# A graph-attention layer on one core: both LayerNorms through ScalarE scale and shift, one GpSimd power for both

## The chip, the core and the metric

The kernel runs on one core of a Trainium2 chip. The core has four compute engines that this text names: TensorE (PE in the profile, with PEld for its weight loads), VectorE (DVE), ScalarE (ACT) and GpSimd (POOL); SyncE (SP) issues most of the transfers. Each engine works through its own list of instructions in order, and the engines meet through semaphores. The metric is the device time of one execution in microseconds.

## What is computed

Eight graphs of 1024 nodes with 128 features go through one layer. The nodes `x` are normalised and clipped at zero, a graph attention with 8 heads of 16 features follows, its result is normalised again with a gain and an offset, goes through ELU and is added to `x`:

```python
def _L0_gnn_ref(x, adj, edge_types, W, a1, a2, edge_emb, ln_gamma, ln_beta):
    Wh = (x @ W).reshape(Bx, Nx, H, HEAD_DIM)
    s1 = jnp.einsum('bnhd,d->bnh', Wh, a1)
    s2 = jnp.einsum('bnhd,d->bnh', Wh, a2)
    e = s1[:, :, None, :] + s2[:, None, :, :] + edge_emb[edge_types]
    e = jnp.where(e > 0, e, 0.2 * e)
    e = jnp.where((adj == 0)[..., None], jnp.float32(-1000000000.0), e)
    alpha = jax.nn.softmax(e, axis=2)
    h = jnp.einsum('bijh,bjhd->bihd', alpha, Wh).reshape(Bx, Nx, OUT_F)
    mu = jnp.mean(h, axis=-1, keepdims=True)
    var = jnp.mean(jnp.square(h - mu), axis=-1, keepdims=True)
    hn = (h - mu) * jax.lax.rsqrt(var + LN_EPS) * ln_gamma + ln_beta
    return jax.nn.elu(hn)
h = jnp.maximum(_layernorm(x, axis=-1), 0.0)
x = x + _L0_gnn_ref(h, adj, adj, ...)
```

The first norm is called the node norm here, the second the output norm.

## The kernel before

**Batches and slots.** One batch is one graph; batch `b` does the heads of graph `b`, beside them the front of graph `b+1` (transposed nodes, scores, values) and the end of graph `b-1` (sums, output norm, ELU), and the node norm of graph `b+2`. Every engine runs its own function `batch` over the heads `h` from 0 to 7; on VectorE one turn of this loop is called a slot. Batches 1 to 5 do all four jobs; batch 0 has no end of an earlier graph (`post` is false), batches 6 and 7 no node norm (`ahead` is false), batch 7 no next graph (`front` is false). Batches 1 to 4 are a loop on the chip, two graphs to a turn.

**Heads.** For each head, eight tiles of 128x1024 bytes say on which side of zero each score lies. ScalarE makes five or six of them (L603, `gen`), GpSimd three or two (L376), in batches 0 and 7 VectorE one (L687). Four heads have a buffer each, so a tile of head `h` waits until TensorE has done head `h-4`. VectorE masks a head's eight tiles in one step (L699, `mask_g`), once all of them are there; in slot `h` it masks head `h+1` and adds up the parts of head `h-1` (L703). TensorE multiplies the masked tiles with the nodes' values (L505), and in four of the heads the mask itself with them (L523), two node tiles at a time; VectorE takes those sums away (L709, L718) before TensorE may make the next.

**Node norm.** VectorE takes mean and variance of graph `b+2` in slot 3 (`ln_in`, L731 to L737). GpSimd (`ln_out`, after its tiles of head 6) raises the variance to -1/2 (`inverse_roots`, L364), negates the mean (L384) and applies both in eight steps of 128x128 (L390). At the end of the batch TensorE transposes the result (L448), ScalarE clips it (L608). Before the first batch the same is done for graphs 0 and 1, whose nodes are loaded into the one buffer `x_ln`, the second when the first has been read; VectorE's statistics of graph 1 stand ahead of the first scores (L744) in its list.

**Output norm.** VectorE takes the statistics in slot 1 (`out_stats`, L844 to L852), subtracts the mean and multiplies by gamma in slot 2, in eight steps with a tile's mean as a pointer (`out_norm`, L857); GpSimd's power (L364) comes after its tiles of head 4; VectorE multiplies by it and adds beta in slot 4 in eight more (`out_beta`, L865). ScalarE's exponential (L633) and two steps on VectorE (L871, L876) make the ELU and add `x_res`, the nodes loaded once more.

**Front.** In slot 4 VectorE takes the largest score from TensorE (L765) and makes exponents, ScalarE their exponentials into `bd` (L628); VectorE multiplies the values by them (L791) and copies them beside the values (L792), then splits the result into three parts (L800, L803).

**ScalarE's list.** ScalarE's other steps stand inside its tiles: `gen(b, p, h, between, at)` calls `between` ahead of tile `at` of head `h`, and all tiles of that head must be counted before VectorE's mask step of it:

```python
for j in range(dve_tiles(b)[h], T - pool_tiles(b)[h]):
    if between and j == at:
        between()
        settle(act)
    nc.scalar.activation(g8[:, h % NG, j, :], s1, ACT.Relu,
                         bias=bigs2[p][:, j, h:h + 1], scale=BIG, saturate=False).then_inc(gen_act, 1)
```

In the turn `h` of ScalarE's and GpSimd's `batch` it is the tiles of head `h+2` that are made, in turns 6 and 7 those of heads 0 and 1 of the next batch.

## Time and profile before

| | us |
|---|---|
| median of three runs | 566.3 (562.35, 566.3, 567.02) |
| the profiled execution | 564.48 |
| its span, first to last instruction | 562.5 |
| VectorE busy | 497.5 |
| TensorE busy (matmuls) | 414.6 |
| ScalarE busy | 404.3 |
| GpSimd busy | 400.4 |
| batches 1 to 5, from VectorE's second mask step of batch 1 to that of batch 6 | 328.94 |

The mean granted clock of TensorE was 0.878. A row of a timeline has its start, its length, engine, line of the code, operation, output and inputs with their shapes, and how many instructions alike stand in it; in brackets stands how long the engine was idle ahead of it, and what ended that. In a row of groups the mean length of one instruction follows the busy time. Busy time on GpSimd and VectorE includes the time in which an instruction that has started is held up by the other engine's.

### The profile page before, as it was taken

The page shows a single profiled execution, that of the slowest core. Times are in us where ns is not written, and L with a number is a line of the kernel's source. Part 1 is how long each engine was busy: PE and PEld are TensorE (multiplying, and loading weights), DVE is VectorE, ACT ScalarE, POOL GpSimd, SP SyncE. Part 2 cuts the span into 40 slices and gives each one's busy share as a digit, 9 for nine tenths or more (in the row PEclk, how much of TensorE's full clock was granted, in tenths as well). Part 3 has the DMA queues.
Part 4 walks back from the last instruction along what each step waited for, and adds up shares of the span by engine and source line. Part 5 has one row for each costly group of instructions (what it writes and reads, how often), then busy time and mean ns, then how long its engine had stood idle before and what let it go on. Part 6 is the DMA issues. An engine that isn't in the chain of part 4 may idle for free.

```text
span 562.5 us, 15658 instructions
## 1 busy us (share of the span) xinstructions
PE 414.6 (74%) x6544; PEld 391.4 (70%) x6544; DVE 497.5 (88%) x858; ACT 404.3 (72%) x419; POOL 400.4 (71%) x268
## 2 busy tenths in 40 slices
PE   0758997795969585895959959597768969772960
PEld 0436996695968585885958949586768869762960
DVE  2378976997999989899799989999899999999797
ACT  1396959893879939788397957989397978992300
POOL 5249888785779887665886878788776896996101
PEclk9977999696979879799878979799797989996995
DMA  6767508493132903239032760419222421200012
GB/s 87 191 230 74 208 20 184 45 207 96 66 125 104 164 38 114 79 106 195 7 113 76 186 119 12 151 60 198 77 77 76 153 76 65 90 1 0 2 40 75
DMA packets 14393, 56.05 MB, mean 100 GB/s; under 512 B 1584, under 2 KB 1968, under 8 KB 10224
## 3 DMA queue, kind: packets, MB, share of 16 engines
q1 hardware_dynamic: 12144, 46.62, 22.8%
q0 software_dynamic: 2176, 8.39, 14.8%
q8 instruction: 54, 0.88, 0.6%
q14 instruction: 19, 0.16, 0.1%
HBM read 75.71 MB, written 4.46 MB: 143 GB/s over the span
## 4 chain that ended last, share of the span: by engine, by line
DVE 53%; PE 21%; issue 15%; ACT 6%; DMA 2%; POOL 1%; DVEq 1%; ACTq 0%; POOLq 0%
PE mps L523 10%; DVE g L699 10%; DVE sumg L703 7%; PE acc L505 7%; DVE agg L857 6%; ACT g L603 6%; DVE agg L865 4%; DVE xp L800 3%; DVE xp L803 3%; DMA x_ln<-in_x_dram 2%; DVE xp L791 2%; DVE stats L731 2%; DVE stats L844 2%; DVE agg L837 2%; DVE num L819 1%
## 5 line engine op out<-in xcount | busy, mean ns | idle before, releaser
L376 POOL TENSOR_SCALAR g<-s1bc,bigs 128x1024 uint8<-128x1024 f32 x157 | 319.2, 2033 | 74.6 <-PE acc L505 62.2
L603 ACT ACTIVATE g<-s1bc,bigs 128x1024 fp8e4<-128x1024 f32 x332 | 348.9, 1134 | 15.9 <-issue 15.9
L505 PE MATMUL acc<-xp,g 128*128 128x102 bf16 x4096 | 207.8, 211 | 20.2 <-DVE xp L803 7.8
L505 PEld LDWEIGHTS acc<-xp,g 128*128 128x128 fp8e4 x4096 | 201.8, 98 | 22.9 <-issue 22.5
L523 PE MATMUL mps<-xp,mask 128*128 128x136 bf16 x1536 | 137.8, 260 | 88.3 <-DVE summ L718 84.3
L523 PEld LDWEIGHTS mps<-xp,mask 128*128 128x128 fp8e4 x1536 | 131.9, 112 | 90.4 <-issue 90.4
L699 DVE TENSOR_TENSOR g<-g,mask 128x2048 uint32<-128x2048 uint32 x64 | 148.2, 2316 | 11.8 <-ACT mask L623 4.6
L364 POOL TENSOR_TENSOR rs<-var,minus_half 128x8 f32<-128x8 f32 x16 | 35.5, 2216 | 65.7 <-DVE var L852 32.4
L703 DVE TENSOR_REDUCE sumg<-acc 128x272 f32<-128x816 f32 x64 | 63.7, 996 | 0.0
L628 ACT ACTIVATE bd<-expo 128x128 f32<-128x128 f32 x8 | 2.5, 310 | 58.1 <-DVE expo L781 58.1
L857 DVE SCALAR_TENSOR_TENSOR agg<-agg,mv,gam 128x128 f32<-128x128 f32 x64 | 37.3, 650 | 0.0
L865 DVE SCALAR_TENSOR_TENSOR agg<-agg,rs,bet 128x128 f32<-128x128 f32 x64 | 30.2, 540 | 0.1
L731 DVE BATCH_NORM_STATS2 stats<-x_ln 128x6 f32<-128x128 f32 x64 | 13.1, 273 | 18.2 <-DMA x_ln<-in_x_dram 18.2
L390 POOL TENSOR_SCALAR xn<-x_ln,neg_mean,rs 128x128 f32<-128x128 f32 x64 | 27.9, 449 | 1.4 <-issue 1.2
L608 ACT ACTIVATE hT<-fps 128x1024 f32<-128x1024 f32 x8 | 8.2, 1023 | 25.6 <-PE fps L448 25.6
L439 PEld LDWEIGHTS mps<-pack,adj 128*128 128x128 fp8e4 x512 | 14.2, 97 | 12.6 <-issue 12.1
L791 DVE TENSOR_TENSOR xp<-fps,bd 128x1024 f32<-128x1024 f32 x16 | 19.4, 1214 | 2.7 <-PE fps L492 2.7
L718 DVE SCALAR_TENSOR_TENSOR summ<-wsum,lone,mps 128x136 f32<-128x136 f32 x64 | 19.8, 350 | 0.9
L439 PE MATMUL mps<-pack,adj 128*128 128x32 bf16 x512 | 15.4, 177 | 6.3 <-DVE mask L725 6.3
L448 PE MATMUL fps<-ident,xn 128*128 128x128 f32 x64 | 10.2, 312 | 13.3 <-POOL xn L390 13.3
L800 DVE TENSOR_TENSOR xp<-xp 128x2176 f32<-128x2176 f32 x8 | 19.3, 2418 | 0.0
L803 DVE TENSOR_TENSOR xp<-xp 128x2176 f32<-128x2176 f32 x8 | 19.3, 2412 | 0.0
(75 smaller groups left out, 336.7 us busy)
## 6 DMA issues: line engine op xcount, KB each, us to landing
s1bc<-s_rows SPq DMA_DIRECT2D x32, 1024.0 KB, 5.8
adj<-in_adj_dram POOLq DMA_DIRECT2D x8, 1024.0 KB, 15.3
x_ln<-in_x_dram SPq DMA_DIRECT2D x8, 512.0 KB, 6.3
x_res<-in_x_dram SPq DMA_DIRECT2D x8, 512.0 KB, 3.8
out_dram<-x_res SPq DMA_DIRECT2D x7, 512.0 KB, 3.2
out_dram<-x_res SPq DMA_DIRECT2D x2, 256.0 KB, 2.0
s_rows<-sT SPq DMA_DIRECT2D x8, 32.0 KB
w_sb<-in_L_gnn_W_dram SPq DMA_DIRECT2D x1, 64.0 KB, 3.3
```

The lines of the kernel that those rows point to most:

```text
L364: pool.tensor_tensor(rs_[:, :], var_[:, :], minus_half[:, :], ALU.pow).then_inc(done, 1)
L376: pool.tensor_scalar(gu8[:, h % NG, j, :], s1bc[:, h, :], BIG, bigs2[p][:, j, h:h + 1], ALU.mult, ALU.add).then_inc(gen_pool, 1)
L505: last = nc.tensor.matmul(acc[h % 2][:, t, 0:CP].rearrange("p (a c) -> p a c", a=PARTS), g8[:, h % NG, j, t * P:(t + 1) * P], xp16[p][:, j ...
L523: last = nc.tensor.matmul(mps[:, c, 0:H * V].rearrange("p (h c) -> p h c", h=H), mask8[p][:, j, t * P:(t + 1) * P], xp16[p][:, j, :, a, V: ...
L603: nc.scalar.activation(g8[:, h % NG, j, :], s1, ACT.Relu, bias=bigs2[p][:, j, h:h + 1], scale=BIG, saturate=False).then_inc(gen_act, 1)
L699: v.tensor_tensor(g[:, h % NG, :, :], g[:, h % NG, :, :], mask[p][:, :, :], ALU.bitwise_and).then_inc(g_done, 1)
L703: v.tensor_reduce(sumg[p][:, :, h, :], acc[h % 2][:, :, 0:CP].rearrange("p t (a c) -> p t c a", a=PARTS), axis=AX.X, op=ALU.add).then_inc( ...
L791: v.tensor_tensor(q[:, :, c * V:c * V + DH], wh, f.broadcast_to([P, T * H, DH]), ALU.mult).then_inc(values_done, 1)
L800: v.tensor_tensor(w[1], w[0], up[0], ALU.subtract).then_inc(rest1, 1)
L803: v.tensor_tensor(w[2], w[1], up[1], ALU.subtract).then_inc(xp_done, 1)
L857: v.scalar_tensor_tensor(agg[:, t, :], agg[:, t, :], mv2[:, t, 0:1], gam[:, :], ALU.subtract, ALU.mult).then_inc(p_gam, 1)
L865: v.scalar_tensor_tensor(agg[:, t, :], agg[:, t, :], rs2[:, t:t + 1], bet[:, :], ALU.mult, ALU.add).then_inc(p_z, 1)
```

## The change

- Both norms become `scale * x + shift` on ScalarE, with scale = (variance)^-1/2 and shift = -mean * scale, eight steps of 128x128 each: `unit_in` for the nodes (inside the tiles of head 0 of the next batch), `unit_out` for the output (inside the tiles of head 5, ahead of its fifth tile). GpSimd's eight steps (L390), its negation (L384) and VectorE's sixteen (L857, L865) go.
- One power on GpSimd serves both norms: `var`, `rs`, `mv` and the new `shift` have two halves, 0 for nodes and 1 for output. It stands where the output norm's power stood, after the tiles of head 4, and waits for both variances. For that `ln_in` moves from slot 3 to slot 2. VectorE makes both shifts in one step (`shifts`) in slot 3, ahead of TensorE's sums.
- Gamma and beta are applied by VectorE to the whole tile of 128x1024, one step each, in slot 4 (`affine`), after `unit_out`. In the tail this is done by halves.
- Graph 1's nodes are loaded into `x_res` at the start, ahead of the constants `a12`; its statistics and `unit_in(1)` read them there. `x_ln` takes graph 2 when graph 0 has been read; the load of `x_res` for graph 0 waits for `unit_in(1)`.
- The exponentials go straight into the value tile `xp` (`factor`), and the two copies of L792 go. `thr` is made only where VectorE makes tiles, after `bigs2`, which has a semaphore of its own.

VectorE in the middle of a batch, before: the mask step of head 3 (first row) to the output norm's last row of steps; `agg` is the output, `stats`, `mv` and `var` belong to a norm, `lone`, `summ` and `smax` to TensorE's sums.

```order
L699 TENSOR_TENSOR g<-g,mask 128x2048
...
L751 TENSOR_SCALAR bigs<-sn 128x64
L857 SCALAR_TENSOR_TENSOR agg<-agg,mv,gam 128x128 x8
...
L699 TENSOR_TENSOR g<-g,mask 128x2048
...
L731 BN_STATS stats<-x_ln 128x6 x8
...
L709 TENSOR_SCALAR lone<-mps 128x2
...
L699 TENSOR_TENSOR g<-g,mask 128x2048
...
L865 SCALAR_TENSOR_TENSOR agg<-agg,rs,bet 128x128 x8
```

And now, from the variance of the node norm, which has come into slot 2:

```order
L762 TENSOR_SCALAR var<-mv 128x8
...
L721 TENSOR_TENSOR g<-g,mask 128x2048
...
L725 TENSOR_REDUCE sumg<-acc 128x8x34
L767 SCALAR_TENSOR_TENSOR shift<-mv,rs 128x16
...
L740 SCALAR_TENSOR_TENSOR summ<-wsum,lone,mps 128x136 x2
L793 TENSOR_SCALAR smax_diag<-ident,smax 8x8
...
L721 TENSOR_TENSOR g<-g,mask 128x2048
...
L891 TENSOR_TENSOR agg<-agg,gam 128x1024
L893 TENSOR_TENSOR agg<-agg,bet 128x1024
```

The first L721 masks head 4, the second head 5; between shift and the second stand only the short steps for TensorE's sums.

ScalarE at the same place, before, from the second mask half (`mask<-mps`) through the tiles of heads 4, 5 and 6:

```order
L623 ACTIVATE mask<-mps 128x1024
L603 ACTIVATE g<-s1bc,bigs 128x1024 x2
...
L603 ACTIVATE g<-s1bc,bigs 128x1024 x6
...
L603 ACTIVATE g<-s1bc,bigs 128x1024 x4
...
L628 ACTIVATE bd<-expo 128x128
```

and now:

```order
L619 ACTIVATE mask<-mps 128x1024
L599 ACTIVATE g<-s1bc,bigs 128x1024 x2
...
L599 ACTIVATE g<-s1bc,bigs 128x1024 x4
...
L643 ACTIVATE agg<-agg,shift,rs 128x128 x8
L599 ACTIVATE g<-s1bc,bigs 128x1024 x2
...
L599 ACTIVATE g<-s1bc,bigs 128x1024 x4
...
L624 ACTIVATE xp<-expo 128x2x64
```

The eight steps on `agg` stand between the fourth and the fifth of head 5's six tiles.

The diff, without declarations and counts of semaphores that follow from the rest:

```diff
--- before.py
+++ after.py
...
 def _(sp):
     sp.dma_start(x_ln[:, :, :].rearrange("p (k r) f -> p k r f", k=K), nodes(x[0, :, :])).then_inc(x_ln_ld, 16)
     sp.dma_start(w_sb[:, :], W).then_inc(const_ld, 16)
+    sp.dma_start(tiles(x_res[:, :, :]), nodes(x[1, :, :])).then_inc(x_second_ld, 16)
...
-    def load_x_ln(n):
-        sp.wait_ge(ln_done, n)
+    def load_x_ln(n, left=None):
+        sp.wait_ge(ln_done, n if left is None else left)
         sp.dma_start(tiles(x_ln[:, :, :]), nodes(graph(x, n))).then_inc(x_ln_ld, 16)
...
     def load_x_res(n):
-        if not is_zero(n):
+        if is_zero(n):
+            sp.wait_ge(ln_done, 2)
+        else:
             sp.wait_ge(out_st, n * 16)
         sp.dma_start(tiles(x_res[:, :, :]), nodes(graph(x, n))).then_inc(x_res_ld, 16)
...
-    load_x_ln(1)
+    load_x_ln(2, 1)
     scores_out(0, 0)
     for t_, v in ((gam, gamma), (bet, beta)):
         sp.dma_start(t_[:, :], v.rearrange("(a d) -> a d", a=1).broadcast_to([P, F])).then_inc(affine_ld, 16)
-    load_x_ln(2)
...
-    def inverse_roots(n, var_done, var_, rs_, done):
-        pool.wait_ge(var_done, n + 1)
-        pool.tensor_tensor(rs_[:, :], var_[:, :], minus_half[:, :], ALU.pow).then_inc(done, 1)
+    def inverse_roots(which):
+
+        width = T * (which.stop - which.start)
+        pool.tensor_tensor(rs[:, which, :].rearrange("p a t -> p (a t)"), var[:, which, :].rearrange("p a t -> p (a t)"),
+                           minus_half[:, 0:width], ALU.pow).then_inc(roots_done, 1)
...
-    def ln_out(n):
-        inverse_roots(n, ln_var, var, rs, ln_rs)
-        pool.tensor_scalar(neg_mean[:, :], mv[:, :, 0], -1.0, None, ALU.mult).then_inc(ln_neg, 1)
-        pool.wait_ge(ln_rs, n + 1)
-        pool.wait_ge(ln_neg, n + 1)
-        if n:
-            pool.wait_ge(hT_ps, n)
-        for t in range(T):
-            last = pool.tensor_scalar(xn[:, t, :], x_ln[:, t, :], neg_mean[:, t:t + 1], rs[:, t:t + 1],
-                                      ALU.add, ALU.mult)
-        last.then_inc(ln_done, 1)
-
-    ln_out(0)
-    ln_out(1)
+    for n in range(2):
+        pool.wait_ge(ln_var, n + 1)
+        inverse_roots(slice(n, n + 1))
...
-                inverse_roots(b - 1, p_var, var2, rs2, p_rs)
-            if h == 4 and ahead:
-                ln_out(b + 2)
+            if h == 2:
+                if ahead:
+                    pool.wait_ge(ln_var, b + 3)
+                if post:
+                    pool.wait_ge(p_var, b)
+                inverse_roots(slice(0 if ahead else 1, 2 if post else 1))
...
-    inverse_roots(Bn - 1, p_var, var2, rs2, p_rs)
+    pool.wait_ge(p_var, Bn)
+    inverse_roots(slice(1, 2))
...
     def exps(n, p):
         act.wait_ge(expo_step, (n + 1) * 4)
-        nc.scalar.activation(bd[:, :, :, :], expo[:, 0:2, :, :], ACT.Exp).then_inc(exp_done, 1)
+        nc.scalar.activation(factor[p], expo[:, 0:2, :, :], ACT.Exp).then_inc(exp_done, 1)
         nc.scalar.activation(rho[p][:, :, :], expo[:, 2, :, :], ACT.Exp).then_inc(exp_done, 1)
...
+    def unit_in(n):
+
+        act.wait_ge(shift_done, n + 1)
+        if not is_zero(n):
+            act.wait_ge(hT_ps, n)
+        settle(act)
+        source, half = (x_res, 1) if isinstance(n, int) and n == 1 else (x_ln, 0)
+        for t in range(T):
+            last = nc.scalar.activation(xn[:, t, :], source[:, t, :], ACT.Identity, bias=shift[:, half, t:t + 1],
+                                        scale=rs[:, half, t:t + 1])
+        last.then_inc(ln_done, 1)
+
+    def unit_out(n):
+        act.wait_ge(shift_done, n + 4)
+        settle(act)
+        for t in range(T):
+            nc.scalar.activation(agg[:, t, :], agg[:, t, :], ACT.Identity, bias=shift[:, 1, t:t + 1],
+                                 scale=rs[:, 1, t:t + 1]).then_inc(p_unit, 1)
...
     act.wait_ge(ws_done, 1)
     for h in range(2):
         nc.scalar.activation(w_rep[:, h, :], w_s[:, h:h + 1].broadcast_to([P, P]), ACT.Copy).then_inc(w_rep_done, 1)
+    unit_in(0)
...
-    gen(0, 0, 1)
+    gen(0, 0, 1, lambda: unit_in(1), 2)
...
+            if post and h == 3:
+                step = lambda: unit_out(b - 1)
+                at = 4
...
+            if ahead and post and h == 6:
+                step = lambda: unit_in(b + 2)
             if front and not post and h in (6, 7):
-                step = lambda: mask_out(b + 1, 1 - p, h - 6)
+                step = lambda: (mask_out(b + 1, 1 - p, h - 6), unit_in(b + 2) if h == 6 else None)
...
+    unit_out(Bn - 1)
...
-    def ln_in(n):
-        dve.wait_ge(x_ln_ld, (n + 1) * 16)
+    def ln_in(n, source=x_ln, half=0):
+        if half:
+            dve.wait_ge(x_second_ld, 16)
+        else:
+            dve.wait_ge(x_ln_ld, 16 if is_zero(n) else n * 16)
         for t in range(T):
...
-        v.tensor_scalar(var[:, :], mv[:, :, 1], EPS, None, ALU.add).then_inc(ln_var, 1)
+        v.tensor_scalar(var[:, half, :], mv[:, half, :, 1], EPS, None, ALU.add).then_inc(ln_var, 1)
+
+    def shifts(n, which):
+
+        dve.wait_ge(roots_done, n + 1)
+        v.scalar_tensor_tensor(shift[:, which, :], mv[:, which, :, 0], -1.0, rs[:, which, :], ALU.mult,
+                               ALU.mult).then_inc(shift_done, 1)
...
-        v.tensor_scalar(thr[p][:, :, :], sn[:, :, H:2 * H], -1.0, None, ALU.mult).then_inc(thr_done, 1)
-        v.tensor_scalar(bigs2[p][:, :, :], sn[:, :, H:2 * H], BIG, None, ALU.mult).then_inc(thr_done, 1)
+        v.tensor_scalar(bigs2[p][:, :, :], sn[:, :, H:2 * H], BIG, None, ALU.mult).then_inc(bigs2_done, 1)
+        if any(dve_tiles(n)):
+            v.tensor_scalar(thr[p][:, :, :], sn[:, :, H:2 * H], -1.0, None, ALU.mult).then_inc(thr_done, 1)
...
         for c in range(2):
-            f = bd[:, c, :, :].rearrange("p t (h a) -> p (t h) a", a=1)
+            f = q[:, :, c * V + DH:(c + 1) * V]
             v.tensor_tensor(q[:, :, c * V:c * V + DH], wh, f.broadcast_to([P, T * H, DH]), ALU.mult).then_inc(values_done, 1)
-            v.tensor_copy(q[:, :, c * V + DH:(c + 1) * V], f).then_inc(values_done, 1)
...
-    def out_norm(n):
-
-        for t in range(T):
-            v.scalar_tensor_tensor(agg[:, t, :], agg[:, t, :], mv2[:, t, 0:1], gam[:, :], ALU.subtract,
-                                   ALU.mult).then_inc(p_gam, 1)
-
-    def out_beta(n):
-        dve.wait_ge(p_rs, n + 1)
+        v.tensor_scalar(var[:, 1, :], mv[:, 1, :, 1], EPS, None, ALU.add).then_inc(p_var, 1)
+
+    def affine(n, t=slice(0, T), k=0):
+
+        dve.wait_ge(p_unit, n * T + t.stop)
         dve.wait_ge(bet_done, 1)
-        dve.wait_ge(p_gam, (n + 1) * T)
-        for t in range(T):
-            v.scalar_tensor_tensor(agg[:, t, :], agg[:, t, :], rs2[:, t:t + 1], bet[:, :], ALU.mult,
-                                   ALU.add).then_inc(p_z, 1)
+        w = t.stop - t.start
+        g_, b_ = (a[:, :].rearrange("p (a f) -> p a f", a=1).broadcast_to([P, w, F]) for a in (gam, bet))
+        v.tensor_tensor(agg[:, t, :], agg[:, t, :], g_, ALU.mult).then_inc(p_gam, 1)
+        dve.wait_ge(p_gam, n + 1 + k)
+        v.tensor_tensor(agg[:, t, :], agg[:, t, :], b_, ALU.add).then_inc(p_z, 1)
...
-        dve.wait_ge(p_z, (n + 1) * T)
         dve.wait_ge(x_res_ld, (n + 1) * 16)
         for i, t in enumerate([slice(k * R, (k + 1) * R) for k in range(K)]):
+            dve.wait_ge(p_z, n + 1 + i)
...
-    ln_in(1)
+    shifts(0, slice(0, 1))
+    ln_in(1, x_res, 1)
+    shifts(1, slice(1, 2))
...
             if h == 2:
                 if front:
                     keep_scores(b + 1, 1 - p)
-                if post:
-                    out_norm(b - 1)
-            if h == 3 and ahead:
-                ln_in(b + 2)
+                if ahead:
+                    ln_in(b + 2)
+            if h == 3:
+                shifts(b + 2, slice(0 if ahead else 1, 2 if post else 1))
...
             if h == 4 and post:
-                out_beta(b - 1)
+                affine(b - 1)
...
-    out_norm(Bn - 1)
-    out_beta(Bn - 1)
+    shifts(Bn + 2, slice(1, 2))
+    for k in range(K):
+        affine(Bn - 1, slice(k * R, (k + 1) * R), k)
     out_elu(Bn - 1)
```

## Rows read from the trace of the kernel before

**Rows 1.** Page, part 1: busy us (share of the span) xinstructions of each engine.

```profile
PE 414.6 (74%) x6544; PEld 391.4 (70%) x6544; DVE 497.5 (88%) x858; ACT 404.3 (72%) x419; POOL 400.4 (71%) x268
```

**Rows 2.** Busy time by stretch: PE, PEld, DVE, ACT, POOL; clock; DMA.

```profile
101.76:430.70 328.94, 256.04 (x4052) 244.31 (x4053) 307.98 (x522) 256.15 (x263) 252.11 (x159) 0.87 0.41 105
...
300.74:365.86 65.12, 50.94 (x824) 48.61 (x821) 61.84 (x106) 51.38 (x53) 52.13 (x32) 0.90 0.40 103
...
430.70:489.87 59.17, 51.31 (x875) 48.85 (x873) 56.91 (x89) 51.99 (x54) 49.38 (x21) 0.97 0.24 87
...
489.87:552.80 62.93, 39.13 (x679) 38.41 (x676) 58.01 (x105) 25.52 (x25) 26.49 (x14) 0.88 0.06 23
```

**Rows 3.** Timeline of VectorE in batch 4, slots 2 to 4.

```profile
320.73 5.35 DVE L857 SCALAR_TENSOR_TENSOR agg<-agg,mv,gam 128x128 f32<-128x128 f32 x8
...
326.00 2.28 DVE L699 TENSOR_TENSOR g<-g,mask 128x2048 uint32<-128x2048 uint32 x1
...
329.12 1.63 DVE L731 BATCH_NORM_STATS2 stats<-x_ln 128x6 f32<-128x128 f32 x8
...
331.69 0.16 DVE L709 TENSOR_SCALAR lone<-mps 128x2 f32<-128x2 f32 x1
...
332.63 2.27 DVE L699 TENSOR_TENSOR g<-g,mask 128x2048 uint32<-128x2048 uint32 x1
...
338.16 0.17 DVE L765 COPY m_bc<-fps 128x8 f32<-128x8 f32 x1 [2.34 <-PE fps L487]
...
340.65 4.87 DVE L865 SCALAR_TENSOR_TENSOR agg<-agg,rs,bet 128x128 f32<-128x128 f32 x8
```

**Rows 4.** Timeline of GpSimd in batch 4: the two powers.

```profile
316.78 3.82 POOL L364 TENSOR_TENSOR rs<-var,minus_half 128x8 f32<-128x8 f32 x1 [0.95 <-DVE var L852]
...
331.84 1.64 POOL L364 TENSOR_TENSOR rs<-var,minus_half 128x8 f32<-128x8 f32 x1 [2.57 <-DVE var L737]
```

**Rows 5.** Timeline of ScalarE in batch 4.

```profile
304.29 0.31 ACT L612 ACTIVATE hsum_rep<-hsum 128x128 f32<-128x128 f32 x1
...
304.50 5.29 ACT L603 ACTIVATE g<-s1bc,bigs 128x1024 fp8e4<-128x1024 f32 x5
...
318.65 12.56 ACT L603 ACTIVATE g<-s1bc,bigs 128x1024 fp8e4<-128x1024 f32 x12
...
340.05 0.31 ACT L628 ACTIVATE bd<-expo 128x128 f32<-128x128 f32 x1 [8.83 <-DVE expo L781]
```

**Rows 6.** Groups by line and shape, whole run: busy us, mean ns, idle before.

```profile
L603 ACT ACTIVATE g<-s1bc,bigs 128x1024 fp8e4<-128x1024 f32 x332 | 348.9, 1134 | 15.9 <-issue 15.9
...
L623 ACT ACTIVATE mask<-mps 128x1024 uint32<-128x1024 f32 x14 | 14.0, 1003 | 0.0
...
L837 DVE TENSOR_TENSOR agg<-num,rden 128x1024 f32<-128x1024 f32 x7 | 12.5, 1790 | 0.2
```

**Rows 7.** Timeline of all engines at the start.

```profile
9.24 0.24 POOL L384 TENSOR_SCALAR neg_mean<-mv 128x8 f32<-128x8 f32 x1
...
9.66 3.46 POOL L390 TENSOR_SCALAR xn<-x_ln,neg_mean,rs 128x128 f32<-128x128 f32 x8 [0.18 <-POOL neg_mean L384]
...
21.46 0.47 PE L476 MATMUL fps<-w_sb,hsum_rep 128*128 128x128 f32 x2
...
21.64 1.64 DVE L731 BATCH_NORM_STATS2 stats<-x_ln 128x6 f32<-128x128 f32 x8 [13.48 <-DMA x_ln<-in_x_dram]
...
24.20 0.23 DVE L744 TENSOR_TENSOR sn<-fps,edge 128x64 f32<-128x64 f32 x1
```

**Rows 8.** Timeline of VectorE at the end of batch 0.

```profile
95.60 2.98 DVE L699 TENSOR_TENSOR g<-g,mask 128x2048 uint32<-128x2048 uint32 x1 [4.62 <-ACT mask L623]
```

**Rows 9.** Timeline of VectorE in batch 7 and after the last head.

```profile
511.03 4.56 DVE L857 SCALAR_TENSOR_TENSOR agg<-agg,mv,gam 128x128 f32<-128x128 f32 x8
...
552.72 2.18 DVE L857 SCALAR_TENSOR_TENSOR agg<-agg,mv,gam 128x128 f32<-128x128 f32 x8
```

**Rows 10.** Timeline of GpSimd after the last head.

```profile
552.89 1.66 POOL L364 TENSOR_TENSOR rs<-var,minus_half 128x8 f32<-128x8 f32 x1 [25.21 <-DVE var L852]
```

44 lines of the change are left out of this document (21 added, 23 removed).

## The prediction

> **What bounds the kernel now.** I read the page's busy shares first, then the time cut into stretches, then the timelines of single engines inside one batch. VectorE is the busiest engine, 88% of the span [rows 1]. The stretches say more: batches 1 to 5 take 328.94 us, 65.8 each, and in batch 4, taken as the pattern, VectorE is busy 61.84 of 65.12 us while ScalarE has 51.38, GpSimd 52.13 and TensorE 50.94 [rows 2]. So in the middle of the kernel the period is VectorE's own work plus its few waits; the reader is to see one such wait, 2.34 us at L765 for a matmul [rows 3], and that ScalarE idles 8.83 us at one place [rows 5]. The start, batch 6, batch 7 and the tail have other limits and get terms of their own.
>
> **Middle batches: what goes.** The change takes two rows of eight small steps off VectorE: L857 from 320.73 to the next step at 326.00, 5.27 us, and L865 from 340.65, some 4.8 us to its end and the next step [rows 3]. That is 0.6 to 0.66 us for one 128x128 step; the same eight take 2.18, 0.27 each, after the last head, where GpSimd has been idle for 25 us [rows 9, 10]. More than half of what is removed is thus time spent beside GpSimd's work, not arithmetic. The copies behind L791 and the scaling at L750 go too; I count them at nothing.
>
> **What is added on VectorE.** One step for the shift (0.3, as the other small steps) and two whole-tile multiplications and additions of 128x1024. Bounds: half of the 2.28 of a 128x2048 step that loses nothing to GpSimd [rows 3], 1.15, and the 1.79 mean of L837 [rows 6], which does. The second one stands behind a wait on the first, as L837 stands behind L835, so I take 1.15 + 1.45 = 2.6. VectorE's own balance for a batch: 5.3 + 4.8 - 2.6 - 0.3 = 7.2 us less.
>
> **The new wait.** What was one step on GpSimd beside VectorE becomes a relay: variance on VectorE (slot 2), power on GpSimd, shift on VectorE (slot 3), eight ScalarE steps in the middle of the tiles of head 5, then two more tiles, and only then can VectorE mask head 5, the first thing of slot 4. In the order shown above, VectorE has 0.94 us of work between its shift and that mask (331.69 to 332.63 [rows 3]). Walked from the moment T when the variance of the node norm is there:
> - Power. The mask step of head 4 starts at T as well. Before, the power that met this situation took 3.82, against 1.64 where VectorE left it alone [rows 4]: it waits for the 2.28 to end. The new power has 16 elements a partition where it had 8. Bounds: no dearer (1.64), twice as dear (3.3). A GpSimd step on the same 8 elements that only multiplies takes 0.24 [rows 7], so nearly all of the 1.64 looks like work per element; I take 3.06. Power done: T + 5.35.
> - Shift: T + 5.65.
> - Eight ScalarE steps on 128x128 with scale and bias from the tile. No such row exists. Below: a 128x128 step without pointers is followed by the next 0.21 later (304.29 to 304.50 [rows 5]). A pointer adds 0.13 to a step (1134 against 1003 ns [rows 6]); two of them on the whole 0.31 of the step with no overlap make 0.57. I take 0.42, twice the pointer's price on a little less than the step's length. Eight: 3.36, T + 9.0 (range 1.7 to 4.6).
> - Two g tiles at 1.05 (12.56 for 12 [rows 5]): T + 11.1. Range T + 8 to T + 12.6.
>
> Without the wait VectorE would reach that mask at T + 4.4: 6.63 for slot 3 as it was (326.00 to 332.63), less the 2.57 of the variance that moved a slot ahead (329.12 to 331.69), plus the shift [rows 3]. So the relay costs 6.7. In exchange the 2.34 wait at L765 goes, because the matmul it waited for starts when slot 3 ends and has then 5 us more. Period: 65.1 - 7.2 - 2.3 + 6.7 = 62.3.
>
> Does ScalarE keep up? 51.38 plus sixteen steps at 0.42 is 58.1, under 62.3, and the 8.8 idle us of [rows 5] are where it did its waiting. The node norm's eight steps, in the tiles of the next batch's head 0, are hidden by that. GpSimd loses eight steps, one multiplication and one power, 5 to 7 us; it now waits for the variance with head 5's tiles behind it, but does them in the 5 us in which VectorE stands. The load of the next nodes is released by ScalarE's last step instead of GpSimd's, later in the batch, but still three slots ahead of its reader; in SyncE's queue only the store of the previous graph and the next load of x_res stand behind it, and their readers are as far off. If that cover were gone, each load would show with the 13.48 us of [rows 7] once per batch. Writing the exponentials straight into xp is the same 128 elements a partition (0.31 [rows 5]) and costs nothing I can see; L791 reads them there. The walk gives 62.3; from the mean of 65.8, which holds some waits that batch 4 has not, I take 3.4 a batch: five times, -17.
>
> **The other stretches.**
> - Start: VectorE stands 13.48 us for the second graph's nodes, and the scores queue behind their statistics until 24.20, though TensorE had them at 21.93 [rows 7]. With the nodes loaded early that wait goes, but the chain to TensorE's scores grows by the shift and by small constants that land behind 512 KB, against ScalarE's 3.36 for GpSimd's 3.46 and 0.42 [rows 7]: about +1. Net -1.3, not -13.
> - Batch 0: its end waits for ScalarE (4.62 us at 95.60 [rows 8]), which gets eight more steps ahead of that: +3.4, and some +0.5 for the power in slot 2.
> - Batch 6 (59.17): no node norm; VectorE loses 7 us of work, but ScalarE, with 51.99 and now 3.4 more [rows 2], paces it: +0.5.
> - Batch 7: L857's 4.56 us [rows 9] leave the path to TensorE's next sums; part comes back at head 5: -4.
> - Tail: normalising was 2.18 beside a power of 1.66 [rows 9, 10]; now power 1.7, shift 0.3, four ScalarE steps 1.8, and the halves of gamma and beta behind them. Worked through to the last store: +2.6.
>
> **Sum.** The profiled execution took 564.5 (span 562.5 and 2 around it), 1.8 under the median of 566.3. -1.3 + 3.9 - 17 + 0.5 - 4 + 2.6 = -15.3, so 549; I give 548, since what was counted at nothing can only help.
>
> **A rule against the change.** The Trainium skill, "ScalarE: Activation LUTs", section Rules for kernel authors, says to use VectorE, not ScalarE, for multiplying and adding. Undisturbed, rows and rule agree: 0.27 on VectorE against 0.31 on ScalarE without any pointer. In the loop VectorE pays 0.6 to 0.66, so the rule would decide only if ScalarE became the bound, the third rival. The same page, section What ACT_TABLE_LOAD costs, gives 93 ns for a pointer operand and the same for the overlap; an estimate from it is 0.39 a step, and the period would be 62.0.
>
> **Rivals.**
> - The relay is short: the power costs no more for 16 elements and the ScalarE steps 0.3. Mask at T + 8.8, period 60, five batches -29: 537. For it: the power of 3.82 fits under the work of slot 3. Against: 0.24 for a plain step.
> - No change: the tiles that GpSimd did beside the removed steps now stand in front of VectorE's large ones, which lose 0.64 each as L837 does (1.79 against 1.15). Five such hits a batch give a period of 65.5 and, with the 1.7 of the other terms, 565; three give 558: I put it at 562. For it: more than half of the removed time was such loss. Against: the new wait of 6.7 us gives GpSimd free time for five tiles.
> - Slower: ScalarE becomes the bound. From 0.9 a step on, 51.4 + 16 x 0.9 = 65.8 is the whole old period; at 1.0, five batches cost +1.6 each, batch 0 and the tail some 5 more each: 564.5 + 8 + 1.7 + 10 = 584. Against: no 128x128 row is over 0.31. A change of function table between the new function and the others would act alike, but the changed order holds a single table load.
>
> **Chances.** Forecast (542 to 557) 0.58, short relay 0.21, no change 0.13, slower 0.08. About 1% is what a measurement of this kernel can tell from no change. Faster by over 1%: the forecast and the short relay, 0.79; within: 0.13; slower: 0.08. The range runs from the short relay's time to the near side of no change, 536 to 560.
>
> **What would show it.** Right: VectorE idle 5 to 7 us a batch before the mask of head 5, released by ScalarE; no wait at L765's successor; power near 3 undisturbed; periods of 61 to 63. Wrong: a period over 64, ScalarE steps over 0.6, or a batch 0 that ends no later.

## The result, and the profile after

The changed kernel takes 546.3 us (median of 4 runs, 544.58 to 551.7) against 565.2 in the same comparison: a ratio of 0.9686, 95% interval 0.9602 to 0.977. The forecast was 548.0 with a range of 536 to 560. The profiled execution is the slowest of the four (551.7, span 549.9; the other spans are 542.8 to 545.8), so the terms below add up to 12.6 us, the difference of the two profiled spans, while the medians differ by 18.9. In the table of the experiments the medians are of all executions, and the ratios leave out three slow ones, over 1.5% longer than the fastest of their kernel, among them the profiled executions of e9 and e11.

Page, part 1, of the kernel after (busy us, share of the span, instructions):

```profile
PE 416.1 (76%) x6544; PEld 391.8 (71%) x6544; DVE 459.1 (83%) x737; ACT 453.1 (82%) x547; POOL 364.0 (66%) x191
```

Beside [rows 1], VectorE has 38 us less and 121 instructions fewer, ScalarE 49 us more, GpSimd 36 us less. ScalarE took on more busy time than VectorE gave up, and the kernel is still faster: ScalarE had the room.

Busy time by stretch of the kernel after (from, to, length; PE, PEld, DVE, ACT, POOL; clock, DMA share, GB/s): batches 1 to 5, batch 4, batch 6, batch 7 to the last variance, the tail.

```profile
102.14:418.44 316.30, 255.33 (x4048) 242.91 (x4049) 278.14 (x442) 285.25 (x344) 236.16 (x108) 0.89 0.42 111
293.51:356.17 62.66, 51.19 (x830) 48.79 (x828) 55.21 (x89) 57.48 (x70) 48.72 (x22) 0.89 0.42 108
418.44:477.27 58.83, 50.33 (x836) 47.98 (x834) 53.51 (x74) 57.30 (x64) 43.77 (x21) 0.94 0.24 86
477.27:538.15 60.88, 42.95 (x722) 42.17 (x719) 55.70 (x91) 28.39 (x33) 25.11 (x13) 0.87 0.07 25
538.15:549.90 11.75, 0.00 (x0) 0.00 (x0) 5.52 (x9) 4.39 (x10) 1.64 (x1) 0.50 0.12 45
```

Against [rows 2]: the five middle batches take 316.30 where they took 328.94; batch 4 takes 62.66 where it took 65.12, and in it VectorE's work falls from 61.84 to 55.21. VectorE now stands some 7 us in this batch. The next views show where.

Timeline of VectorE of the kernel after, batch 4, slots 2 to 4 (start, us, what, idle before and what ended it); it answers to [rows 3]:

```profile
315.86 0.17 DVE L762 TENSOR_SCALAR var<-mv 128x8 f32<-128x8 f32 x1
316.12 2.29 DVE L721 TENSOR_TENSOR g<-g,mask 128x2048 uint32<-128x2048 uint32 x1
...
321.24 0.18 DVE L767 SCALAR_TENSOR_TENSOR shift<-mv,rs 128x16 f32<-128x16 f32 x1 [1.91 <-POOL rs L366]
...
326.93 2.49 DVE L721 TENSOR_TENSOR g<-g,mask 128x2048 uint32<-128x2048 uint32 x1 [4.48 <-ACT g L599]
...
330.26 0.15 DVE L797 COPY m_bc<-fps 128x8 f32<-128x8 f32 x1
...
330.84 0.92 DVE L812 TENSOR_SCALAR expo<-expo 128x64 f32<-128x64 f32 x1
...
332.49 1.50 DVE L891 TENSOR_TENSOR agg<-agg,gam 128x1024 f32<-128x1024 f32 x1
334.02 2.02 DVE L893 TENSOR_TENSOR agg<-agg,bet 128x1024 f32<-128x1024 f32 x1
335.97 2.28 DVE L721 TENSOR_TENSOR g<-g,mask 128x2048 uint32<-128x2048 uint32 x1
```

Timelines of GpSimd and of ScalarE of the kernel after, same place; they answer to [rows 4] and [rows 5]:

```profile
316.12 5.08 POOL L366 TENSOR_TENSOR rs<-var,minus_half 128x16 f32<-128x16 f32 x1 [7.54 <-DVE var L762]
```

```profile
321.54 3.19 ACT L643 ACTIVATE agg<-agg,shift,rs 128x128 f32<-128x128 f32 x8 [4.23 <-DVE shift L767]
324.63 6.33 ACT L599 ACTIVATE g<-s1bc,bigs 128x1024 fp8e4<-128x1024 f32 x6
```

This is the relay, to be read across the three engines. The variance ends and the mask step of head 4 starts at T = 316.12. GpSimd starts its power then and ends it at 321.20. VectorE has waited 1.91 us for it and computes the shift at 321.24. ScalarE has waited 4.23 us for that and does its eight steps from 321.54; its tiles follow at 324.63, and VectorE's mask of head 5 waits 4.48 us for them. The wait for the matmul in front of L765 is gone: its successor L797 has no bracket.

Timeline of all engines of the kernel after at the start, answering to [rows 7]:

```profile
10.30 1.64 DVE L756 BATCH_NORM_STATS2 stats<-x_res 128x6 f32<-128x128 f32 x8
...
20.49 2.25 PE L469 MATMUL fps<-w_s,hT 128*128 128x16 f32 x16
...
23.17 0.23 DVE L775 TENSOR_TENSOR sn<-fps,edge 128x64 f32<-128x64 f32 x1 [8.32 <-PE fps L472]
```

The statistics of the second graph run at 10.30, where they stood for a transfer until 21.64; the scores now wait for TensorE and start 1.0 us earlier.

End of batch 0 of the kernel after, VectorE's timeline, answering to [rows 8]:

```profile
96.62 2.34 DVE L721 TENSOR_TENSOR g<-g,mask 128x2048 uint32<-128x2048 uint32 x1 [7.66 <-ACT mask L619]
```

The tail of the kernel after, all engines, answering to [rows 9, 10]:

```profile
538.20 1.64 POOL L366 TENSOR_TENSOR rs<-var,minus_half 128x8 f32<-128x8 f32 x1 [28.49 <-DVE var L883]
539.86 0.17 DVE L767 SCALAR_TENSOR_TENSOR shift<-mv,rs 128x8 f32<-128x8 f32 x1 [1.75 <-POOL rs L366]
540.15 3.18 ACT L643 ACTIVATE agg<-agg,shift,rs 128x128 f32<-128x128 f32 x8 [20.07 <-DVE shift L767]
541.83 0.69 DVE L891 TENSOR_TENSOR agg<-agg,gam 128x512 f32<-128x512 f32 x1 [1.80 <-ACT agg L643]
```

Here the relay lies open: power, shift and half of ScalarE's steps, 3.6 us from 538.20 to 541.83, where before eight steps on VectorE stood beside the power.

### The profile page after: what moved, and what is told of

It is laid out like the page before. It is cut to its first block, busy times and chain, and to the rows that moved or that the text cites. A ratio compares the mean times of both kernels' runs of the same rounds, so it can differ in the third digit from the quotient of the medians.

```text
span 549.9 us, 15617 instructions
## 1 busy us (share of the span) xinstructions
PE 416.1 (76%) x6544; PEld 391.8 (71%) x6544; DVE 459.1 (83%) x737; ACT 453.1 (82%) x547; POOL 364.0 (66%) x191
## 4 chain that ended last, share of the span: by engine, by line
DVE 35%; issue 29%; ACT 15%; PE 12%; POOL 7%; DVEq 1%; POOLq 0%; ACTq 0%
ACT g L599 9%; DVE g L721 7%; DVE sumg L725 6%; POOL rs L366 5%; PE acc L501 4%; PE mps L519 4%; ACT agg L643 3%; DVE xp L831 3%; DVE xp L834 3%; DVE xp L823 2%; DVE agg L891 2%; DVE agg L868 2%; DVE stats L875 2%; POOL g L379 1%; DVE x_res L898 1%
## 5 line engine op out<-in xcount | busy, mean ns | idle before, releaser
L721 DVE TENSOR_TENSOR g<-g,mask 128x2048 uint32<-128x2048 uint32 x64 | 149.8, 2341 | 42.6 <-ACT g L599 33.9
L366 POOL TENSOR_TENSOR rs<-var,minus_half 128x8 f32<-128x8 f32 (+1 forms) x11 | 37.7, 3425 | 78.9 <-DVE var L762 44.8
L643 ACT ACTIVATE agg<-agg,shift,rs 128x128 f32<-128x128 f32 x64 | 25.5, 480 | 52.9 <-DVE shift L767 52.9
L635 ACT ACTIVATE xn<-x_ln,shift,rs 128x128 f32<-128x128 f32 x56 | 22.2, 480 | 1.7 <-DVE shift L767 1.7
L823 DVE TENSOR_TENSOR xp<-fps,xp 128x1024 f32<-128x1024 f32 x16 | 18.7, 1210 | 1.4 <-PE fps L488 1.4
L444 PEld LDWEIGHTS fps<-ident,xn 128*128 128x128 f32 x64 | 8.3, 162 | 13.9 <-issue 13.8
L488 PE MATMUL fps<-w_sb,hT 128*128 128x128 f32 x128 | 16.2, 280 | 1.2 <-DVE m_bc L797 1.2
L469 PEld LDWEIGHTS fps<-w_s,hT 128*128 128x128 f32 x128 | 15.2, 195 | 1.7 <-issue 1.7
L859 DVE TENSOR_TENSOR num<-num,summ 128x1088 f32<-128x1088 f32 (+3 forms) x10 | 15.2, 1525 | 1.0
```

The lines of the kernel that those rows point to most:

```text
L366: pool.tensor_tensor(rs[:, which, :].rearrange("p a t -> p (a t)"), var[:, which, :].rearrange("p a t -> p (a t)"), minus_half[:, 0:width] ...
L643: nc.scalar.activation(agg[:, t, :], agg[:, t, :], ACT.Identity, bias=shift[:, 1, t:t + 1], scale=rs[:, 1, t:t + 1]).then_inc(p_unit, 1)
L721: v.tensor_tensor(g[:, h % NG, :, :], g[:, h % NG, :, :], mask[p][:, :, :], ALU.bitwise_and).then_inc(g_done, 1)
L823: v.tensor_tensor(q[:, :, c * V:c * V + DH], wh, f.broadcast_to([P, T * H, DH]), ALU.mult).then_inc(values_done, 1)
```

## The experiments

The theory was that two things decide: the price of small VectorE steps beside GpSimd's tiles (what was removed), and the length of the relay (what was added). The rivals were that the steps' price belongs to the steps, and that ScalarE's or GpSimd's load decides and not the relay. All times in us.

| run | against | median (range) | ratio to before, 95% interval |
|---|---|---|---|
| e1 out steps later | after | 538.5 (537.55 to 539.96) | 0.9524, 0.9483 to 0.9564 |
| e2 and shift later | e1 | 535.1 (533.47 to 537.85) | 0.9466, 0.942 to 0.9513 |
| e3 small gamma and beta | after | 578.8 (574.54 to 579.67) | 1.0219, 1.0168 to 1.0271 |
| e4 no GpSimd tiles | before | 512.5 (one run) | none |
| e5 power later | e2 | 531.9 (526.78 to 532.87) | 0.9415, 0.9359 to 0.9472 |
| e6 two powers | after | 541.0 (540.37 to 541.17) | 0.9593, 0.9553 to 0.9633 |
| e7 node norm on GpSimd | after | 550.9 (550.21 to 556.35) | 0.9792, 0.9734 to 0.985 |
| e8 start undone | after | 555.2 (554.47 to 556.24) | 0.9848, 0.9805 to 0.9891 |
| e9 after again | after | 548.9 (545.42 to 554.77) | 0.9695, 0.9657 to 0.9732 |
| e10 node step later in batch 0 | e5 | 525.0 (520.77 to 525.77) | 0.9281, 0.9244 to 0.9319 |
| e11 last graph as before | e10 | 521.3 (517.99 to 526.96) | 0.9217, 0.9173 to 0.9261 |

### e1: the relay made harmless at its end

```diff
-                    if post and h == 3:
-                        step = lambda: unit_out(b - 1)
-                        at = 4
-                    if front and h == 4:
-                        step = lambda: exps(b + 1, 1 - p)
+                    if h == 4:
+                        step = lambda: (unit_out(b - 1) if post else None, exps(b + 1, 1 - p) if front else None)
                         at = 4
```

> Of the changed kernel only this: ScalarE's eight output steps stand in the tiles of head 6, ahead of the exponentials, and no longer in those of head 5. Relay theory: the 4.48 us that VectorE stands before the mask of head 5 go, since ScalarE has made head 5's tiles by T + 5 and VectorE comes there at T + 6 (T: the variance of the node norm). The matmul for the largest score, 5.6 us on TensorE from T + 6.2, is then late again by about 3 us at VectorE's copy of it (L797 before, L765 in the kernel before). Period of batches 1 to 5 from 62.7 to 61 to 61.5 us, whole kernel 6 to 9 us faster than the changed one. Rival (the wait at head 5 is only cover): all of it comes back at the copy, period unchanged, no difference. Rival (ScalarE is the bound): the wait moves to the mask of head 6 or 7, period unchanged.

538.5, 7.8 less than the kernel after; in the traces the five middle batches take 307.8 against 316.3. VectorE's timeline of e1 in batch 4:

```profile
314.76 0.17 DVE L764 SCALAR_TENSOR_TENSOR shift<-mv,rs 128x16 f32<-128x16 f32 x1 [1.91 <-POOL rs L366]
...
317.20 2.29 DVE L718 TENSOR_TENSOR g<-g,mask 128x2048 uint32<-128x2048 uint32 x1 [1.23 <-POOL g L379]
...
321.90 0.17 DVE L794 COPY m_bc<-fps 128x8 f32<-128x8 f32 x1 [1.49 <-PE fps L483]
```

The same work in another order on ScalarE alone takes 3.2 off the wait of 4.48 and gives 1.5 back at L794, the wait that the change had removed. The relay, not ScalarE's load, sets the wait at head 5.

### e2 and e5: the relay taken out from under VectorE's shift, then from under GpSimd's tiles

```diff
-                    if h == 3:
-                        shifts(b + 2, slice(0 if ahead else 1, 2 if post else 1))
...
                         max_diagonal(b + 1)
+                    if h == 3:
+                        shifts(b + 2, slice(0 if ahead else 1, 2 if post else 1))
```

> As the run before, and VectorE makes the shift after the steps for TensorE's sums in slot 3, not ahead of them. Relay theory: the sums are taken at T + 4 instead of T + 6, so TensorE's next sums and the largest score come 2 us earlier; the wait for the power shrinks from 1.9 to about 1 us; VectorE masks head 5 at T + 5.5 (10.8 in the changed kernel) and waits 1 to 2 us for the largest score. Period 59 to 60 us, 13 to 18 us faster than the changed kernel as a whole. Rival (cover): VectorE's wait for the largest score takes all, period 62 or more. Rival (ScalarE is the bound, 58 us of work a batch): waits appear at the masks of heads 6, 7 or 0 and the period stays over 61.

535.1, 11.2 below the kernel after: a miss, the expectation began at 13. GpSimd's and VectorE's timelines of e2 show what was late next:

```profile
306.41 5.08 POOL L366 TENSOR_TENSOR rs<-var,minus_half 128x16 f32<-128x16 f32 x1 [6.33 <-DVE var L759]
```

```profile
313.96 2.29 DVE L718 TENSOR_TENSOR g<-g,mask 128x2048 uint32<-128x2048 uint32 x1 [2.26 <-POOL g L379]
```

GpSimd stands 6.33 us for the variance with head 5's tiles queued behind its power, and the mask waits for these tiles. e5 moves the power behind them:

```diff
-                    if h == 2:
+                    if h == 3:
                         if ahead:
                             pool.wait_ge(ln_var, b + 3)
```

> The second run (output steps in head 6's tiles, shift behind TensorE's sums), and GpSimd's power stands after its two tiles of head 5, not ahead of them. In the second run VectorE waited 2.26 us a batch before the mask of head 5, released by GpSimd, which had stood idle 6.3 us ahead of the power with those two tiles behind it. Theory (the one power holds up the tiles queued behind it): the 2.26 go; 1 to 1.7 of them come back as the wait for the largest score, whose matmuls end 10 us after T. Period from 60.4 on the mean to 59 to 60, 3 to 6 us off the 535.1 of the second run. Rival (GpSimd has no time to spare, its tiles only arrive late elsewhere): period unchanged, waits released by GpSimd at other masks.

531.9, 3.2 less. In its trace the middle batches take 58.2 to 60.2 where e2's took 59.4 to 61.4, 7.6 in five, and VectorE's only regular wait in them is 0.98 in front of the shift. Its mask step of slot 0 in batch 0 comes 6.0 later than e2's (49.52 against 43.55), which hides most of that in the profiled execution; the last section comes back to it.

### e3 and e4: whose is the price of small steps?

e3 does gamma and beta in sixteen steps of 128x128 without pointers, on the kernel after:

```diff
-                v.tensor_tensor(agg[:, t, :], agg[:, t, :], g_, ALU.mult).then_inc(p_gam, 1)
+                for u in range(t.start, t.stop):
+                    last = v.tensor_tensor(agg[:, u, :], agg[:, u, :], gam[:, :], ALU.mult)
+                last.then_inc(p_gam, 1)
```

(and the same for beta).

> Of the changed kernel only this: gamma and beta are applied in eight steps of 128x128 each, sixteen as in the kernel before, without a pointer operand. Collision theory (most of what a small step took was standing behind GpSimd's tiles): the sixteen take 8 to 10 us a batch in place of 3.5, about 0.55 each in the middle of the kernel and 0.27 in the tail; period up by 4.5 to 6 us, the whole time back to that of the kernel before or above it (565 to 575 us). Rival (the small steps were slow because of their pointer operands): 0.27 each, 4.3 us, period up by 1, whole time 549 to 552 us. Rival (a new wait covers it): no difference.

578.8: 32.5 more than the kernel after, and slower than the kernel before. Of VectorE's groups in e3 over the whole run, these are the two:

```profile
L896 DVE TENSOR_TENSOR agg<-agg,bet 128x128 f32<-128x128 f32 x64 | 23.7, 438 | 0.3
L892 DVE TENSOR_TENSOR agg<-agg,gam 128x128 f32<-128x128 f32 x64 | 22.9, 426 | 1.8 <-ACT agg L643 1.8
```

In batch 4 the sixteen steps take 7.0 against the 3.5 of the two large ones, less than expected, and the middle batches take 67.3 on the mean against 63.3. A step takes 0.44 there, not the 0.27 of the rival with the pointers, but also not the 0.6 to 0.66 of the steps before; what makes this rest, the pointers or the place in the batch, is not shown. The two traces differ by 22.8 in span, and the rest of the 32.5 lies in executions that have no trace.

e4 is the kernel before with GpSimd's g tiles left out (they are zeroed once at the start), and the waits for them:

```diff
-                for j in range(T - pool_tiles(b)[h], T):
-                    pool.tensor_scalar(gu8[:, h % NG, j, :], s1bc[:, h, :], BIG, bigs2[p][:, j, h:h + 1],
-                                       ALU.mult, ALU.add).then_inc(gen_pool, 1)
```

> The kernel before, in which GpSimd makes none of its tiles (two or three of eight in each head are left at zero from the start, so the output is not that of the layer); GpSimd still does the powers and the node norm. ScalarE's tiles are as many as before. Collision theory: the sixteen small output steps fall to 0.27 us each, L837 from 1.79 to 1.15 to 1.2 us, and the period from 65.8 to about 56 to 58 us. Rival (they are slow by themselves): 0.6 to 0.66 as before, L837 at 1.79, period above 62.

512.5, and the middle batches take 57.4 on the mean, as expected. Groups of VectorE's steps by shape over the whole run of e4 (count, busy us, mean ns, idle before); L850 and L858 are the eight-step rows that [rows 3] shows as L857 and L865, L830 the large step that [rows 6] shows as L837:

```profile
L858 DVE SCALAR_TENSOR_TENSOR agg<-agg,rs,bet 128x128 f32<-128x128 f32 x64 | 17.5, 347 | 0.1
L850 DVE SCALAR_TENSOR_TENSOR agg<-agg,mv,gam 128x128 f32<-128x128 f32 x64 | 17.5, 345 | 0.0
...
L830 DVE TENSOR_TENSOR agg<-num,rden 128x1024 f32<-128x1024 f32 x7 | 8.6, 1226 | 0.2
```

17.5 us for 64 is 0.27 a step, the 0.27 that the kernel before shows only after its last head. The large step falls from 1.79 to 1.23. With the tiles gone the loss is gone, so the loss was GpSimd's company and not the steps' arithmetic. The Trainium skill, "SBUF — State Buffer", section SBUF: two separate sides, says that a VectorE operation with two SBUF inputs and a GpSimd operation that reads SBUF exclude each other for a whole instruction. These groups agree as far as they go: the loss goes with the tiles, but how long one instruction holds up the other they do not show.

### e6: two short powers in place of one that waits for the later variance

```diff
...
-                        inverse_roots(slice(0 if ahead else 1, 2 if post else 1))
+                    if h == 2 and post:
+                        pool.wait_ge(p_var, b)
+                        inverse_roots(slice(1, 2), roots_out)
+                    if h == 4 and ahead:
+                        pool.wait_ge(ln_var, b + 3)
+                        inverse_roots(slice(0, 1))
```

(with a shift for each.)

> Of the changed kernel only this: two powers of eight elements again, the output's where the one power stands, waiting for the output's variance alone, the node's after GpSimd's tiles of head 6; two shifts, the output's in slot 3, the node's in slot 5. Theory (the relay is paid because the output norm waits for the node norm's variance a slot later): the output's shift finds its power done, ScalarE reaches the output steps without standing, VectorE masks head 5 at T + 8.6 in place of T + 10.8, the 1.91 wait at the shift is gone; period down by about 2 us, 534 to 539 us as a whole. Rival (the second power costs as much as it frees, 1.64 us of GpSimd and its hold on VectorE): 543 to 548 us, as the changed kernel.

541.0, 5.3 less than the kernel after and between the two expectations. GpSimd's and VectorE's timelines of e6:

```profile
302.92 3.81 POOL L368 TENSOR_TENSOR rs<-var,minus_half 128x8 f32<-128x8 f32 x1 [0.95 <-DVE var L891]
...
314.81 1.64 POOL L368 TENSOR_TENSOR rs<-var,minus_half 128x8 f32<-128x8 f32 x1
```

```profile
319.04 2.29 DVE L723 TENSOR_TENSOR g<-g,mask 128x2048 uint32<-128x2048 uint32 x1 [4.29 <-ACT g L601]
```

The first power is early and nobody waits for it any more (no 1.91). The mask of head 5 still waits 4.29: the shift stands in slot 3 behind VectorE's sums, so ScalarE begins its steps only 1.3 earlier, counted from the mask of head 4. The joint power is one part of the relay's price; where the shift stands is another. In the traces the five middle batches take 305.7 against 316.3, the 2.1 a batch that the theory expected, and the rival that a second power costs as much as it frees falls there. The medians differ by only half of that.

### e7: the node norm's eight steps back on GpSimd

```diff
+                    if h == 4 and ahead:
+                        pool.wait_ge(shift_done, b + 3)
+                        pool.wait_ge(hT_ps, b + 2)
+                        for t in range(T):
+                            last = pool.tensor_scalar(xn[:, t, :], x_ln[:, t, :], rs[:, 0, t:t + 1], shift[:, 0, t:t + 1],
+                                                      ALU.mult, ALU.add)
...
```

(and ScalarE's unit_in of the batches is left out.)

> Of the changed kernel only this: from graph 2 on, the node norm's eight steps are GpSimd's again (scale and shift, after its tiles of head 6), not ScalarE's. ScalarE has 3.2 us a batch less, GpSimd 3.5 more. Theory (ScalarE is not the bound in the middle batches, so moving the node norm there neither gains nor costs; in batch 0, whose end waits for ScalarE, it costs): periods of batches 1 to 5 within 0.5 us of the changed kernel's, batch 0 about 3 us shorter, whole time 541 to 546 us. Rival (the node norm's move is where the gain comes from, through GpSimd's freed time): period up by 2 us or more, 556 us or above.

550.9, 4.6 more than the kernel after; neither number was hit. GpSimd's and VectorE's timelines of e7:

```profile
325.04 9.54 POOL L412 TENSOR_SCALAR xn<-x_ln,rs,shift 128x128 f32<-128x128 f32 x8
334.68 27.32 POOL L379 TENSOR_SCALAR g<-s1bc,bigs 128x1024 uint8<-128x1024 f32 x10
```

```profile
362.13 2.29 DVE L726 TENSOR_TENSOR g<-g,mask 128x2048 uint32<-128x2048 uint32 x1 [1.12 <-POOL g L379]
```

The eight steps take GpSimd 9.54 us there (3.46 at the start of the kernel before, [rows 7]); it then works without a break, and VectorE waits for it at the masks of heads 1 and 2. Against the trace of the kernel after, the five middle batches cost 1.9 more in all (under 0.4 each, within the theory's 0.5) and batch 6 costs 1.7 more, while batch 0 is 3.5 shorter: without these steps on ScalarE its wait is 3.97 where it was 7.66. So the two traces come out nearly level (spans 548.9 and 549.9). The 4.6 of the medians lies in executions without a trace, and what moving this work to ScalarE was worth as a whole is not shown.

### e8 and e9: the start, and the kernel after once more

e8 loads graph 1's nodes into x_ln as before, behind graph 0's node norm:

```diff
...
-            load_x_ln(2, 1)
+            load_x_ln(1)
...
-                ln_in(1, x_res, 1)
+                ln_in(1, x_ln, 1)
```

> Of the changed kernel only this: graph 1's nodes are loaded into x_ln behind graph 0's again, and x_res is loaded for graph 0 without a wait. Theory (the load that was waited for 13.48 us hid most of another chain): VectorE's first scores at about 25 us (23.17 in the changed kernel, 24.20 in the kernel before), the first batch's second mask step 2 to 3 us later than 43.9, the whole 2 to 3 us above the changed kernel. Rival (the wait was on the path in full): 10 us or more above. Rival (hidden anyway): no difference at that step.

555.2, 8.9 more than the kernel after, where 2 to 3 were expected. Timeline of all engines of e8 at the start:

```profile
19.57 3.60 PE L467 MATMUL fps<-w_s,hT 128*128 128x16 f32 x16
21.12 1.65 DVE L751 BATCH_NORM_STATS2 stats<-x_ln 128x6 f32<-128x128 f32 x8 [11.66 <-DMA x_ln<-in_x_dram]
...
25.51 0.17 DVE L762 SCALAR_TENSOR_TENSOR shift<-mv,rs 128x8 f32<-128x8 f32 x1 [1.75 <-POOL rs L364]
25.60 0.23 DVE L770 TENSOR_TENSOR sn<-fps,edge 128x64 f32<-128x64 f32 x1
```

The wait for the transfer is back, and now the power and the shift of graph 1 stand ahead of the scores too: they start at 25.60, 2.4 later than in the kernel after. The mask step of slot 0 in batch 0 is 4.5 later (48.45 against 43.93), and everything behind it runs as in the kernel after (its middle batches are 62.3 to 64.2), so the two traces differ by 4.2 in span. But the same sixteen matmuls of the scores took 3.60 here and 2.25 there, and that is not the edit: it is in e9's trace too.

> The changed kernel once more, unaltered, for a second trace of it: its first profiled execution (span 549.9 us) was the slowest of its runs, the others had spans of 542.8 to 545.8. Both theories expect a median of 544 to 548. If the middle batches themselves run shorter in other executions (theory A), a trace with a span of 543 to 545 shows batches 1 to 5 at 62.0 or less each, 4 to 6 us less than the 316.3 of the first trace; if it is the start or the tail that varies (theory B), the five batches come to 315 to 317 again and the first masking step or the last stretch differs by 4 to 6.

548.9 for the unaltered kernel. The profiled execution (span 553.0) was again the longest of its six. Its five middle batches come to 316.4 again, and its mask step of slot 0 is 3.8 later than in the first trace (47.73), with no edit at all: theory B's sign, though on the side of a longer execution. So of e8's 4.5 at the start only 0.7 (against e9's trace) to 2.4 (at the scores) can be put down to the load, and where the executions without a trace win their 4 to 7 us against the traced ones stays open.

### e10 and e11: a version that beats both

e10 is e5 with the node step of batch 0 behind the second mask half:

```diff
-                        step = lambda: (mask_out(b + 1, 1 - p, h - 6), unit_in(b + 2) if h == 6 else None)
+                        step = lambda: (mask_out(b + 1, 1 - p, h - 6), unit_in(b + 2) if h == 7 else None)
```

> The kernel of e5 (531.9 us) with the node step of graph 2 in batch 0 moved from ahead of the second mask half on ScalarE to behind it. Theory: in batch 0 VectorE waits 6.9 us for that mask half, 3.2 of which are the eight node steps ahead of it, so the wait falls to about 3.7 and the kernel to 528.5 to 530. Rival: TensorE's transposes of graph 2 stand behind these steps and ScalarE's tiles of batch 1 move back by the same 3.2, so that the masking of head 1 of batch 1 waits instead and the time stays at 531 to 533.

525.0, 6.9 less than e5. VectorE's timeline of e10 at the end of batch 0:

```profile
92.94 2.58 DVE L718 TENSOR_TENSOR g<-g,mask 128x2048 uint32<-128x2048 uint32 x1 [3.78 <-ACT mask L619]
```

6.86 became 3.78, and batch 0 fell from 58.84 to 55.17. That is the edit's 3.7; 1.4 of it came back in batches 1 to 5, 0.8 of that in slot 0 of batch 1 (8.72 against 7.87), a part of what the rival said. The two traces differ by more, 8.0 in span, because e5's has the late start and e10's the early one (49.52 and 43.53 to the mask step of slot 0). How much of the 6.9 between the medians is the edit's is not shown.

e11 does the last graph as the kernel before did, on VectorE with pointers:

```diff
+                        last = v.scalar_tensor_tensor(agg[:, t, :], agg[:, t, :], mv[:, 1, t, 0:1], gam[:, :], ALU.subtract,
+                                                      ALU.mult)
...
+                        last = v.scalar_tensor_tensor(agg[:, t, :], agg[:, t, :], rs[:, 1, t:t + 1], bet[:, :], ALU.mult,
+                                                      ALU.add)
```

> The kernel of e10 with the last graph's LayerNorm as in the kernel before: sixteen steps of 128x128 on VectorE with the mean and the root as pointers, the first eight of them beside GpSimd's power, and no ScalarE step there. Theory: with GpSimd free of tiles such a step took 0.27 us, so from the variance on the tail goes from 11.75 us to 9.7, and the kernel 1.5 to 2.5 us below that of e10. Rival: the steps cost what they cost beside the tiles (0.65), and the kernel is 2 us or more above e10.

521.3, 3.7 less than e10. Timeline of all engines of e11 in the tail, and its batch 4 by stretch:

```profile
515.77 2.18 DVE L894 SCALAR_TENSOR_TENSOR agg<-agg,mv,gam 128x128 f32<-128x128 f32 x8
515.95 1.66 POOL L366 TENSOR_TENSOR rs<-var,minus_half 128x8 f32<-128x8 f32 x1 [25.42 <-DVE var L879]
517.87 2.18 DVE L901 SCALAR_TENSOR_TENSOR agg<-agg,rs,bet 128x128 f32<-128x128 f32 x8
```

```profile
282.73:340.90 58.17, 51.36 (x822) 49.10 (x820) 56.12 (x89) 57.32 (x70) 52.84 (x22) 0.91 0.44 115
```

The steps cost 0.27 here, as expected with GpSimd free, and the stretch from the variance to the end falls from 11.8, in e10 as in the kernel after, to 9.3; that is 2.4 of the 3.7. As a whole e11's trace is 2.5 longer than e10's, because its start is the late one (6.3 later to the mask step of slot 0 in batch 0). In the middle VectorE (56.12) and ScalarE (57.32 of 58.17) are now both full. This version is 7.8% under the kernel before.

## Why the prediction was right or wrong, step by step

**The mechanism held, with its places.** Counted from T, the forecast had power, shift, end of ScalarE's steps and mask at 5.35, 5.65, 9.0 and 11.1; the trace has 5.08, 5.30, 8.51 and 10.81. The wait that replaced the removed work was put at 6.7 a batch; 1.91 and 4.48 make 6.39, though the forecast's mark of being right had all of it before the mask of head 5, and 1.91 stand before the shift. The matmul's 2.34 went. e1 shows that it was the relay: an edit of ScalarE's order alone gave 7.8 us.

**Power.** 3.06 taken; 5.08 less the mask step's 2.29 leaves 2.79. Twice the elements cost 1.15 more, where twice the price would have been 1.64 more.

**ScalarE's step.** 0.42 taken. Eight take 3.19 of which the last one's own length is 0.48, so they follow each other by 0.387. The Trainium skill, "ScalarE: Activation LUTs", section What ACT_TABLE_LOAD costs, led to an estimate of 0.39, and the trace agrees. The rule of the Trainium skill against the change ("ScalarE: Activation LUTs", section Rules for kernel authors: multiply and add on VectorE, not on ScalarE) did not decide in this kernel: in batch 4 ScalarE is busy 57.48 of 62.66. In e11 it is busy 57.32 of 58.17, so that no room is left there.

**Gamma and beta: the term that was mis-sized.** 1.15 + 1.45 = 2.6 forecast, 1.50 + 2.02 = 3.5 measured. The step of the forecast that failed is that the first of them would lose nothing to GpSimd and the second only half of what L837 loses [rows 6]. VectorE's groups of the kernel after, by shape:

```profile
L893 DVE TENSOR_TENSOR agg<-agg,bet 128x1024 f32<-128x1024 f32 x7 | 12.6, 1794 | 0.2
...
L891 DVE TENSOR_TENSOR agg<-agg,gam 128x1024 f32<-128x1024 f32 x7 | 10.2, 1460 | 0.0
```

On the mean the second takes the whole 1.79 of L837 and the first 1.46. The lower bound of 1.15 was low too: without GpSimd's tiles a step of this size took 1.23 (e4). VectorE's work in batch 4 fell by 6.6 and not by 7.2.

**Middle batches: -17 forecast, -12.6 in the trace.** Two steps failed. The walk for batch 4 was good (62.3 against 62.66), but 3.4 a batch was taken where the walk itself gave 2.8, on the argument that the other batches hold waits that batch 4 has not. Only batch 2 had a large one: it gained 4.9, of which 2.5 come from a wait of 2.62 at its end for which the trace names no engine. Batches 4 and 5 gained 2.5. Batches 1 and 3 gained only 1.3. There the sum had put at nothing that a loss beside GpSimd's tiles can move to a step that the change does not touch. Slot 0 adds two parts of the sums in one step (L828 before, L859 after). VectorE's timeline of the kernel before in batch 3:

```profile
241.00 1.29 DVE L828 TENSOR_TENSOR num<-num,summ 128x1088 f32<-128x1088 f32 x1
```

and of the kernel after in batch 3:

```profile
235.13 1.94 DVE L859 TENSOR_TENSOR num<-num,summ 128x1088 f32<-128x1088 f32 x1
```

In the kernel before, this step took 1.29 in batches 1 and 3 and 1.94 in batches 2 and 4; in the kernel after it takes 1.94 to 2.02 in these four. Without GpSimd's tiles (e4) it takes 1.29 on the mean. In batch 1 GpSimd's next tile began 0.3 after this step in the kernel before and begins 0.4 ahead of it in the kernel after. That is 0.7 of the 1.1 by which batches 1 and 3 gained less than batch 4; slots 2 and 4, with 0.2 each, are the rest. It is the rival called "no change" in small: some of the removed steps' loss moved to a large step in GpSimd's way. By the forecast's own mark (a period over 64 is wrong) batches 1 and 3 with 64.2 and 64.3 count against it.

**Start.** -1.3 forecast, -2.3 to the mask step of slot 0. The size is not shown: in the second trace of the same kernel (e9) this step comes at 47.73, 1.5 later than in the kernel before. That the 13.48 us wait is worth little, because TensorE's scores come next, held.

**Batch 0.** +3.9 forecast, +2.7 measured. The cause was named: the wait grew from 4.62 to 7.66, and e10 took 3.1 off it in e5's order by moving the eight steps alone. The 0.5 for the power did not show.

**Batch 6, batch 7, tail.** +0.5 forecast for batch 6 and -0.3 measured: ScalarE's work rose there from 51.99 to 57.30 and the batch did not follow, since ScalarE had been idle for 7 us of it. -4 for batch 7 and -2.0: head 5 of that batch too waits for the relay (2.54 at its mask), more than "part comes back" allowed. +2.6 for the tail and +2.0.

**The sum.** -2.3 + 2.7 - 12.6 - 0.3 - 2.0 + 2.0 = -12.5 against -15.3 forecast: 551.7 by the trace. The median, 546.3, lies on the other side of the forecast, 548. That the total came out close is in part luck, two errors against each other: the terms promised 2.8 too much for the traced execution, and the other executions are 4 to 7 shorter than the traced one, for a reason that no run here shows.

**The other rivals.** The short relay fell: its mask at T + 8.8 would have needed a power that costs no more for 16 elements. ScalarE as the bound fell in the kernel after, and e1 excludes it there.

## What to carry to other kernels

Before small steps are moved off an engine, look whether the same steps cost less where their neighbour is idle: here 0.27 against 0.66, and then expect part of that loss to move to another step that comes to stand beside the neighbour (here 1.29 to 1.94). When a step becomes a relay over three engines, walk it from the instant at which its input is there, engine by engine, and ask at every hop what is queued behind the waiting instruction; e1, e2 and e5 took 14 us out of this kernel only by changing where each hop stands. A power that serves two users is as late as the later one.

## What the runs showed of the hardware

The tempo of TensorE's fp32 matmuls in the first 33 us differs between executions although the granted clock of the stretch 12 to 25 us is 1.00 (the 2.4 GHz level) in all eleven runs' traces and in those of the kernels before and after. The sixteen matmuls of the scores took 3.60 in e4, e5, e8, e9 and e11, and 1.96 to 2.33 in the others. In e4, e5, e8 and e11 the matmuls went on at about half tempo until 32 to 37 us, with a granted clock of 1.00 recorded up to 33 us. In the changed kernels with 3.60 the mask step of slot 0 in batch 0 came at 47.7 to 49.8, in those without at 43.5 to 44.0. Edit and tempo do not go together (the unaltered kernel after has both, in its two traces), so a difference of 4 to 6 us at this kernel's start says nothing about an edit. What sets the tempo was not found.

Exponentials written into a tile with gaps took ScalarE 434 ns each where packed ones took 310; nothing waited for that here.
